# Attention stage of a graph network kernel: count stores two groups earlier, VectorE's loop cut after a weighing, one tile number loaded per group

**Trace summary.** How to read it: one execution, slowest core, us unless ns; L and a number is a source line. 1 busy time by engine, 2 the same in 40 slices (tenths; PEclk the granted TensorE clock), 3 DMA queues, 4 the chain that set the end, 5 groups by cost and what they waited for, 6 DMA issues and landing times. The chain is left out here.

```text
span 3804.9 us, 71724 instructions
## 1 busy us (share of the span) xinstructions
PE 3235.2 (85%) x17613; PEld 2208.7 (58%) x17614; DVE 2264.9 (60%) x7537; ACT 1505.6 (40%) x3233; POOL 1475.0 (39%) x1510
## 2 busy tenths in 40 slices
PE   2767888888999988867999999999697888988978
PEld 1445666666666666654555555555353666666644
DVE  7576778777888877684222222232443566666768
ACT  3143444444445444424131313130264555555522
POOL 4143333333444434200636363632000266666700
PEclk9878888888889889887999999999899999999989
DMA  3368666666667667823536363534278244444420
GB/s 89 75 223 275 158 159 163 166 162 162 169 170 177 170 162 171 146 64 100 192 112 190 117 190 115 187 122 137 67 190 209 89 125 122 126 122 123 121 50 21
DMA packets 494376, 541.28 MB, mean 142 GB/s; under 512 B 132349, under 2 KB 410571, under 8 KB 493929
## 3 DMA queue, kind: packets, MB, share of 16 engines
q1 hardware_dynamic: 400441, 284.80, 26.9%
q0 software_dynamic: 82592, 237.73, 23.2%
q10 hardware_dynamic: 11280, 18.02, 1.3%
HBM read 414.48 MB, written 105.43 MB: 137 GB/s over the span
## 5 line engine op out<-in xcount | busy, mean ns | idle before, releaser
L1115 POOL DMA_INDIRECT rows<-att_dram,idx x512 | 548.7, 1072 | 831.4 <-PE p_out L1177 709.1
L1177 PE MATMUL p_out<-rows,hot 128*128 128x266 f32 x2048 | 607.1, 422 | 0.4 <-DVE rows L1322 0.4
L1678 PE MATMUL p_lo<-cbuf,parts 128*128 128x400 f16 x1750 | 582.1, 333 | 0.0
L1679 PE MATMUL p_hi<-cbuf,parts 128*128 128x400 f16 x1750 | 581.9, 333 | 0.0
L1749 POOL DMA_INDIRECT rec_dram<-records,edge_place x416 | 410.4, 986 | 407.4 <-PE p_hi L1782 199.0
L2261 POOL DMA_INDIRECT col_rows<-col_dram,m_idx x440 | 415.9, 945 | 254.4 <-issue 141.6
L1177 PEld LDWEIGHTS p_out<-rows,hot 128*128 128x128 f32 x2048 | 384.0, 209 | 49.9 <-DVE rows L1322 0.7
L1322 DVE TENSOR_TENSOR rows<-rows 128x512 f32<-128x512 f32 x512 | 350.1, 684 | 85.1 <-ACT rows L1083 85.1
L1706 DVE TENSOR_TENSOR node_sum<-p_hi,low_sb 128x400 f32<-128x400 f32 x80 | 46.0, 575 | 543.9 <-ACT low_sb L1697 543.9
L1077 ACT CAST x_sb<-counts 128x1500 f32 x128 | 180.9, 1413 | 229.7 <-DMA count_dram<-x_sb 194.7
L1697 ACT ACTIVATE low_sb<-p_lo 128x400 f32<-128x400 f32 x80 | 39.7, 503 | 568.0 <-PE p_hi L1679 563.4
(11 more groups left out here) (462 smaller groups left out, 6255.2 us busy)
## 6 DMA issues: line engine op xcount, KB each, us to landing
cbuf<-count_dram SPq DMA_DIRECT2D x40, 2500.0 KB
count_dram<-x_sb SPq DMA_DIRECT2D x90, 384.0 KB
dl_rep<-dl_dram SPq DMA_DIRECT2D x128, 256.0 KB
g_rows<-count_dram SPq DMA_DIRECT2D x25, 800.0 KB, 4.7
rec_dram<-blank ACTq DMA_DIRECT2D x1, 17600.0 KB, 76.2
m_group_rows<-rec_dram SPq DMA_DIRECT2D x110, 160.0 KB, 2.3
records<-in_edges POOLq DMA_DIRECT2D x32, 520.0 KB, 5.6
count_dram<-x_sb SPq DMA_DIRECT2D x30, 448.0 KB
```

The lines of the kernel that those rows point to most:

```text
L1115: nc.gpsimd.indirect_dma_start(rows[r][:, u, :], None, att_dram, bass.IndirectOffsetOnAxis(ap=idx[r][:, u:u + 1].bitcast(U32), axis=0)).th ...
L1177: m = nc.tensor.matmul(p_out[:, side, 0:HALF], hot[k][:, u, :], rows[k][:, u, side * HALF:(side + 1) * HALF], start=(u == 0), stop=(u == U ...
L1678: nc.tensor.matmul(p_lo[m][:], parts[:, k, m, 1, :], cbuf[q][:, k, :], start=(k == 0), stop=(k == NT - 1))
L1679: r = nc.tensor.matmul(p_hi[m][:], parts[:, k, m, 0, :], cbuf[q][:, k, :], start=(k == 0), stop=(k == NT - 1))
```

**Old kernel.**

- time, median of 3 runs: 3817.98 us (3796.64 to 4006.89)
- the profiled execution, its own time: 3806.55 us
- its span in the trace: 3804.9 us
- busy: TensorE, VectorE: 3235.2 us (85%), 2264.9 us (60%)
- busy: ScalarE, GpSimd: 1505.6 us (40%), 1475.0 us (39%)
- mean granted TensorE clock: 0.922 of full speed

**Computes.**

```python
h = jnp.maximum(_layernorm(x, axis=-1), 0.0)
x = x + _L0_gnn_ref(h, edge_index, ...)
...
def _gat_conv(x, src, dst, W, a_src, a_dst, bias, heads, out_ch, n_nodes):
    h = (x @ W).reshape(n_nodes, heads, out_ch)
    alpha_s = jnp.einsum('nhc,hc->nh', h, a_src)
    alpha_d = jnp.einsum('nhc,hc->nh', h, a_dst)
    e = jax.nn.leaky_relu(alpha_s[src] + alpha_d[dst], negative_slope=0.2)
    m = jax.ops.segment_max(e, dst, num_segments=n_nodes)
    ex = jnp.exp(e - m[dst])
    denom = jax.ops.segment_sum(ex, dst, num_segments=n_nodes)
    a = ex / (denom[dst] + 1e-16)
    msg = h[src] * a[:, :, None]
    out = jax.ops.segment_sum(msg, dst, num_segments=n_nodes)
```

**Change tried.** The pieces of a finished round go out two groups earlier: groups 2 and 3 of a round now store pieces 0 and 1 of the round just before, groups 0 and 1 pieces 2 and 3 of the round two back; what is left after the loop shrinks from two rounds to one and a half. VectorE's `work` is cut in two, `start` (the scores up to the first weighing) and `end` (the rest), and its loop body goes from `end` of a group to `start` of the group four later, so that the loop turns behind the first weighing. In place of 6 tile numbers (VectorE) and 4 (TensorE) loaded at the head of each round, one is loaded per group, VectorE's at the beginning of `end`, TensorE's in front of `node_tops`; VectorE loads one more at the head of its loop body.

```diff
--- before.py
+++ after.py
@@ -996,8 +996,9 @@
                             sp.dma_start(dl_rep[q][:], dl_dram[bass.ds(g * U, U), :].partition_broadcast(P)).then_inc(rep_in[q], 16)
                             if isinstance(g, int) and g == 1:
                                 sp.dma_start(x_dram, x_sb[:]).then_inc(x_out, 16)
-                            if not (isinstance(i, int) and i < 2):
-                                store(i - 2, PIECE[k], PIECE[k + 1], i * 64 + (k * 16 - 112))
+                            if not (isinstance(g, int) and g < 6):
+                                piece = (k + 2) % 4
+                                store(i - 2 + k // 2, PIECE[piece], PIECE[piece + 1], i * 64 + (k * 16 - 80))
 
                         def store(r, first, last, before):
                             sp.wait_ge(evacuated, r * 4 + 4)
@@ -1022,9 +1023,9 @@
                         sp.dma_start(wu[:], a["Wu"].rearrange("(k p) d -> p k d", k=4)).then_inc(c_in, 16)
                         for name, w in (("b1", slice(0, 256)), ("b2", slice(256, HD)), ("bu", slice(HD, HD + D))):
                             sp.dma_start(brow[:, w], a[name].partition_broadcast(P)).then_inc(c_in, 16)
-                        for r in range(ROUNDS - 2, ROUNDS):
-                            store(r, 0, NT, (ROUNDS - 2) * 64 + (r - ROUNDS + 2) * 16 + 16)
-                        sp.wait_ge(stored, (ROUNDS - 2) * 64 + 48)
+                        store(ROUNDS - 2, PIECE[2], NT, ROUNDS * 64 - 80)
+                        store(ROUNDS - 1, 0, NT, ROUNDS * 64 - 64)
+                        sp.wait_ge(stored, ROUNDS * 64 - 48)
                         sp.dma_start(x_sb[:], x_dram).then_inc(x_back, 16)
 
                     @block.scalar
@@ -1195,7 +1196,7 @@
                             return nc.tensor.matmul(counts[:, bass.ds(at, WC)] if v else counts[:, 0:WC], lo_hot[q][:, v, :], key_hot[q][:, v, :],
                                                     start=False, stop=True, skip_group_check=True)
 
-                        def work(j, k, tiles):
+                        def work(j, k):
                             q = k % 2
                             keep_clock(2)
                             if within(j, 1):
@@ -1206,6 +1207,7 @@
                                 carry(nc.s_assert_within(word & (CARRY - 1), 0, HALVES - WD,
                                                          skip_runtime_bounds_check_because="the word's low bits are such a column when it is made"))
                             if within(j, 1):
+                                (tile,) = read_registers(nc, group_table, j + 1, 1, ET.PE, NT - 1)
                                 node_tops(j + 1, (k + 1) % 4)
                             pe.wait_ge(hots_ready, j + 1)
                             for v in range(CS):
@@ -1220,7 +1222,7 @@
                             keep_clock(2)
                             add_up(j, k, 2)
                             if within(j, 1):
-                                look_up(j + 1, tiles[k])
+                                look_up(j + 1, tile)
                             add_up(j, k, U - 1)
 
                         def at_word(word, v):
@@ -1233,11 +1235,6 @@
 
                             for i in range(n):
                                 nc.tensor.matmul(idle[:], ident16[:], nothing[:, 0:240], start=True, stop=True, skip_group_check=True)
-
-                        def body(i, last):
-                            tiles = read_registers(nc, group_table, i * 4 + 1, 3 if last else 4, ET.PE, NT - 1)
-                            for k in range(4):
-                                work(i * 4 + k, k, tiles)
 
                         pe.wait_ge(empty_ready, 1)
                         turn(0)
@@ -1245,10 +1242,13 @@
                         node_tops(0, 0)
                         look_up(0, read_registers(nc, group_table, 0, 1, ET.PE, NT - 1)[0])
                         turn(1)
-                        body(0, False)
-                        with pe.Fori(1, GROUPS // 4 - 1) as i:
-                            body(i, False)
-                        body(GROUPS // 4 - 1, True)
+                        for k in range(4):
+                            work(k, k)
+                        with pe.Fori(1, ROUNDS - 1) as i:
+                            for k in range(4):
+                                work(i * 4 + k, k)
+                        for k in range(4):
+                            work(GROUPS - 4 + k, k)
 
                     @block.vector
                     def _(dve):
@@ -1335,8 +1335,7 @@
                             own = flat(acc[:, bass.ds(tile, 1), :]).rearrange("p (s n) -> p s n", s=2)
                             TT(own, own, p_out[:, :, 0:HALF], ALU.add).then_inc(added, 1)
 
-                        def work(j, k, i, tile_before, tile_after, places):
-                            o.enter(j)
+                        def start(j, k, i, tile_before):
                             q = k % 2
                             before, ahead = not is_first(j), within(j, 1)
                             dve.wait_ge(rows_in[k], i * 64 + 64)
@@ -1363,10 +1362,11 @@
                                 add_sums(j - 1, tile_before)
                             dve.wait_ge(weight_ready, j + 1)
                             weigh(j, k, 0)
-                            if not ahead:
-                                for u in range(1, U):
-                                    weigh(j, k, u)
-                                return
+
+                        def end(j, k, i, places):
+                            o.enter(j)
+                            q = k % 2
+                            (tile_after,) = read_registers(nc, group_table, j + 1, 1, ET.DVE, NT - 1)
                             n = o.did(no_edge(j + 1))
                             count_hots(j + 1, 1 - q, 2, 3)
                             o.need(n)
@@ -1392,7 +1392,15 @@
                             count_hots(j + 1, 1 - q, 5, CS)
                             if within(j, 2):
                                 run_up(j + 2, q, (i + (k + 2) // 4) * 2 + (k + 2) % 4 // 2)
-                            assert o.n == PER - (not places)
+                            return tile_after
+
+                        def round_of(i, groups, places):
+                            (tile,) = read_registers(nc, group_table, i * 4, 1, ET.DVE, NT - 1)
+                            for k in range(groups):
+                                after = end(i * 4 + k, k, i, places)
+                                start(i * 4 + k + 1, (k + 1) % 4, i + (k + 1) // 4, tile)
+                                tile = after
+                            return tile
 
                         tile = read_registers(nc, group_table, 0, 1, ET.DVE, NT - 1)[0]
                         run_up(0, 0, 0)
@@ -1408,23 +1416,18 @@
                         count_hots(0, 0, 0, CS)
                         run_up(1, 1, 0)
 
+                        start(0, 0, 0, None)
                         o.begin(PER)
-                        tiles = (None, *read_registers(nc, group_table, 0, 5, ET.DVE, NT - 1))
-                        for k in range(4):
-                            work(k, k, 0, tiles[k], tiles[k + 2], True)
+                        round_of(0, 4, True)
                         for first, last, places in ((1, NT, True), (NT, ROUNDS - 1, False)):
                             if not places:
                                 o.leave(first * 4)
                                 o.begin(PER - 1, first * 4)
                             with dve.Fori(first, last) as i:
-                                tiles = read_registers(nc, group_table, i * 4 - 1, 6, ET.DVE, NT - 1)
-                                for k in range(4):
-                                    work(i * 4 + k, k, i, tiles[k], tiles[k + 2], places)
-                        tiles = (*read_registers(nc, group_table, GROUPS - 5, 5, ET.DVE, NT - 1), None)
-                        for k in range(4):
-                            work(GROUPS - 4 + k, k, GROUPS // 4 - 1, tiles[k], tiles[k + 2], False)
-                        o.need(o.n)
-                        tile = tiles[4]
+                                round_of(i, 4, places)
+                        tile = round_of(ROUNDS - 1, 3, False)
+                        for u in range(1, U):
+                            weigh(GROUPS - 1, 3, u)
                         scale_sums(GROUPS - 1, 1, tile)
                         add_sums(GROUPS - 1, tile)
                         dve.wait_ge(added, GROUPS)
```

**After the run.** Run time went up by 0.82%.

| | before | after |
|---|---|---|
| time, median of 15 runs each | 3797.67 us (3780.64 to 4006.89) | 3829.29 us (3821.96 to 3846.72) |
| ratio | | 1.0082, 95% interval 1.0057 to 1.0107 |
| span of the profiled execution | 3804.9 us | 3820.6 us |
| busy: TensorE, VectorE | 3235.2, 2264.9 us | 3216.5, 2271.5 us |
| busy: ScalarE, GpSimd | 1505.6, 1475.0 us | 1509.3, 1489.2 us |

What follows compares the result with a forecast made beforehand. No engine is full in the touched stage; a VectorE, TensorE and ScalarE chain bounds each group. Stores 165 plus loop 25 minus loads 10 gave 180 us off 3818 us: 3638 us, range 3580 to 3715.

Steps and rivals of the forecast that it cites:

- 165 from the stores: ScalarE's store wait once a round should vanish, the disturbed group falling from 14.75 to about 9.2 us: 5.5 us over 30 rounds.
- 25 from the loop: VectorE's idle time at each loop turn, 2.1 us, should shrink by 0.9 us a round, about 25 us.
- 10 back for the loads per group: Loads of one number per group are hidden or cost some 0.1 us a group, up to 12 us; 10 in the sum.
- the price of the turn: VectorE's 2.1 us stand at each loop turn was to shrink behind a 0.7 us weighing, leaving some 1.2 us.
- 1.2 us to stay: Idle time expected to remain at VectorE's turn, since the next operation follows that weighing without a gap today.
- The way named to the other side: Gathers, broadcasts and stores press on busy DMA engines, ScalarE's wait moves to late rows: about 3800 us; within 2% had 0.06.
- 37.6 us a round: Forecast length of a round of four groups in the touched stage after the change, from 43.6 us.

**Why the prediction was wrong.**

The forecast was 3638 us, 180 us less than the 3818 us known then: 165 from the stores, 25 from the loop, 10 back for the loads per group. Measured was 3829 us, 0.8% more than before (3798 us in the same set of runs). The stage runs in rounds of four groups, one turn of each engine's loop a round; VectorE runs rounds 1 to 24 in its first loop and 25 to 30 in a second one.

- **The main cause of the measured time: VectorE loads instructions again at each of 23 loop turns.** The change made the body of VectorE's first loop longer (270 to 279 instructions) and moved it; as it now lies, each turn from round 2 on stops VectorE 6.3 us on average at the first operation and 1.7 us more three operations on (147.1 us and 39.3 us between 300 and 1500 us), while 116 packets of instructions more than before come in, 5 a turn and at the stops. With 16 empty instructions ahead of that loop and nothing else, the changed kernel took 3596 us, 233 us less, and the packets were gone; with 25 empty instructions ahead of its loop, the kernel before went from 3802 us (its median beside that run) to 3900 us and showed two such gaps (7.3 and 0.9 us) and the same number of packets. So the place of the loop in the program is the cause, and not the turn's new position, its loads or the stores. Slow were the loops at 651 to 929 and 654 to 923, quick those at 629 to 898 and 667 to 945; what it is in the place that makes a turn load instructions again was not shown.
- **The step of the prediction that failed** is the price of the turn: it took "VectorE stands 2.1 us at each turn" as something that turning the loop could only make smaller, and "1.2 us to stay" as the rest. Where instructions aren't loaded again this was near (0.7 to 1.0 us remained). In rounds 2 to 24 it was 8.0 us. Neither the length of the loop body nor its place was looked at; a case in which the same instructions a few places further on cost 8 us a turn was in no term and in no rival.
- **The stores were read rightly.** ScalarE's wait vanished (170.6 to 0.7 us), and with the stores moved forward alone the kernel took 3604 us, 198 us less than before, against 165 forecast. The 165 were 5.5 us a round, all in the group that waited for the store; that group gave 4.4 us (the forecast took a single one of 14.75 us, the mean is 14.3, and it ended at 9.9, not 9.2), and the groups on either side, for which this term had nothing, gave 2.0 us. So the sum came near partly by luck. The granted clock rose with it, from 0.89 to 0.98 between 400 and 1400 us.
- **The loop was to bring 25 us and brings hardly anything.** All parts together, with the 16 empty instructions, took 3596 us, inside the forecast's range, and the stores alone 3604: the intervals of the two ratios overlap. The turn's idle time was 2.0 us a turn before, but 1.04 us with the stores moved alone, so only 0.1 to 0.3 us were left for the turned loop to win. And with the old stores it won nothing: the group with the turn took 1.7 us less, and the two behind it, which stand behind ScalarE's wait for the store, 2.2 us more. The turned loop and the loads per group without the earlier stores, with the 16 empty instructions, took 3821 us, 0.5% more than before.
- **The loads per group cost nothing that shows:** the last group of a round took 8.8 us with them and without them, so the 10 us set aside for them were not needed.
- **The way named to the other side**, that crowded DMA engines would hold back rows and end at about 3800 us, did not happen: they were busy 0.80 of the time with the stores moved alone, and rounds took 36.9 us.
- **Why the loss is so small:** the gain and the new stop nearly cancel. Rounds 25 to 30, whose own loop lies well, fell from 43.7 to 35.5 us, a little more than the forecast's 37.6 us a round asked for; rounds 3 to 24 rose from 43.3 to 46.9 us, of which the stop and what follows from it is 10.5 us (36.4 us when the loop is moved on by 16 instructions). That the time ended so near to the old one is chance.

**What to carry to other kernels.**

Count the instructions of a loop body and note where it begins whenever a change touches an engine's program, even ahead of the loop: 16 empty instructions were worth 233 us here, 25 others cost 97. An idle time put down to "issue" right behind a loop turn (6.3 us on average here), with a second one a fixed few operations on (1.7 us), and packets on the instruction queue in step with the rounds (5 a turn), were its signs; a quick test is the same kernel with some empty instructions ahead of the loop. And a part of a change that looks lost should be measured with the other parts away, since here the stores were right all along.

**What the runs showed of the hardware that wasn't expected.**

The load of six tile numbers into VectorE's registers, one such load a turn, differs between two kernels with the same VectorE program. The line of the loads, before and with the stores moved alone (count, then minimum, median and maximum in ns):

```profile
L134 DVEq TENSOR_LOAD <-group_table x33: 566/2376/4217, 198.5 to 1580.2; - x33
```
```profile
L134 DVEq TENSOR_LOAD <-group_table x33: 567/1406/4034, 200.2 to 1382.4; - x33
```

In the changed kernel a load of one number took 0.31 us:

```profile
L134 DVEq TENSOR_LOAD <-group_table x160: 300/310/1350, 199.2 to 1624.8; - x160
```

The load and the turn's idle time fell together, the load from 2.4 to 1.4 us and the idle time from 2.0 to 1.0, so the loads were most of the old turn. Why they took longer in one kernel was not tried. TensorE's load of four numbers at the same turn also fell, from 1.64 to 1.01 us. And the kernel before, moved on by 25 empty instructions and with its old stores, had both: VectorE's load took 1.40 us between 400 and 1350 us, where it came some 6 us later than TensorE's, and 2.33 us between 1400 and 1650 us, where the two came together as before; TensorE's stayed at 1.63 and 1.54. So the same load takes either time within one execution; what decides it was not tried.

The other surprise is how steeply the placement counts. Idle time of one engine grew from 0.9 to 7.9 us a round, and a round lost 10.5 us: 7.3 in the group with the stop and 3.1 in the next one, in which VectorE waited for TensorE alone (3.2 us a round; none without the stops). The mean granted clock of TensorE between 400 and 1400 us was 0.87 in place of 1.00.
